# Softmax scaling moved from the exponentials to the P times V result, with 1/sum spread over partitions by a matmul

## The chip, the cores and the metric

The kernel runs on one core of a Trainium2 chip. The metric is device time in microseconds of one execution. Three runs of the kernel before took 1103.80, 1105.23 and 1111.07 us, median 1105.23 us.

## The reference

A macaron block over x of shape (16, 256, 128), all in f32: a feed-forward with 8 experts and top-1 routing, attention, and the same feed-forward again, each on a layer norm of x and each added to x:

```
x = x + 0.5 * ffn(layernorm(x))
x = x + attn(layernorm(x))
x = x + 0.5 * ffn(layernorm(x))

# attn: 16 heads of 64, T = 256, rotary positions on q and k
attn = softmax(einsum('bhqd,bhkd->bhqk', q, k) * scale, axis=-1)
out  = einsum('bhqk,bhkd->bhqd', attn, v)
out  = out.transpose(0, 2, 1, 3).reshape(B, T, H * hd) @ Wo
```

The softmax divides each row of exponentials by its sum over the keys. The sum belongs to one (batch, head, query), so it can be divided out of the 256 probabilities of a query, or out of its 64 outputs.

## The kernel before

Three stages follow one another: the first feed-forward (until about 170 us), attention (until about 945 us), the second feed-forward. Attention walks over 16 batches (b). A batch has two halves of 4 slots; each slot takes one pair of heads, g = 0 to 7 (NP = 8). So there are 128 pairs. All engines run their own hand-ordered program, and semaphores that count up join them.

A pair passes through three slots, as a software pipeline. `behind(b, g, lag)` names the pair that is `lag` slots older. In slot g:

- **PE** (`pe_slot`): the scores of pair g (L805, four matmuls, two 64-row halves of the array, into banks 0 to 3); then the four transposes of E of the older pair g-1, head x=0 (`pe_turn_e`, L814, into bank 4); an extra piece A; the four transposes of head x=1, into the same bank 4; an extra piece B; P times V of pair g-2 (`pe_pv`, L827); in some slots an extra piece C. The extra pieces prepare the next half: projections of x by Wq, Wk, Wv (L786), transposes of q and k (L794), the output projection by Wo of the batch before (L833), and the turning of x (L780). In s=1 of each half A, B and C are projections; in s=2 of the first half A and B are the two Wo products; in s=2 of the second half A and B are projections.
- **ACT** (`act_batch`): copies the turned head 0 of g-1 from bank 4 to ET (L973), four exponentials of pair g with their row sums (L980, `total`), the copy of head 1 of g-1, in some slots copies of V (L958), and the copy of the P times V result of g-2 from bank 5 to OT (`act_ot`, L968).
- **DVE** (`dve_slot`): row maxima of pair g (L1072), rotary products (`dve_rope`, L1055 and L1058) or copies of turned q and k (`dve_qk`, L1065), then `dve_recip`: the reciprocal of the four sums (L1078) and the scaling of E of head x=0 (L1082, two instructions), then more rotary products.
- **POOL** (`pool_batch`): the scaling of E of head x=1 (`pool_prob`, L1188, two instructions) and, in s=1 and s=2, the sums of the rotary products (`pool_rot`, L1181). In batch 0 also indirect gathers for the first feed-forward (L752).

E holds query rows on partitions, so 1/sum is a per-partition scalar there. After P times V the result is turned: bank 5 holds the head's 64 output rows (two heads on 128 partitions) by 256 queries. P times V sends its product to columns 0 to 255 of bank 5; columns 256 to 511 are unused. Head x goes to partitions 64x to 64x+63, so each matmul of `pe_pv` uses one 64-column half of the array, and the two heads alternate.

A program statement `pe.matmul` on f32 data stands in the trace as two MATMUL and two LDWEIGHTS records; a transpose as one of each. The projections of L786 are f32r, one record each.

Of the kernel before, what the change touches and what calls it, by code (L numbers as in the profile page):

```python
# [26 lines left out]
P = 128  # L27
# [58 lines left out]
def macaron_kernel(nc, x, wq, wk, wv, wo, wr, br, w1, b1, w2, b2, consts, out):  # L86
# [9 lines left out]
    with ExitStack() as ctx:  # L96
# [60 lines left out]
        total = sb("total", [P, 2, 2, QT])  # L157
        recip = sb("recip", [P, 2, 2, QT])
        E = sb("E", [P, 2, 2, QT, SEQ])
# [94 lines left out]
        recip_set = sem("recip_set")  # L254
        dve_prob_set = sem("dve_prob_set")
        pool_prob_set = sem("pool_prob_set")
        et_mm = sem("et_mm")
# [502 lines left out]

        T_BANK, PV_BANK, LAST_WO_BANK = 4, 5, 7
        NP = HEADS // 2
        REST_AT = 1 + PT // 4
# [45 lines left out]
        def pe_turn_e(pe, b, g, x):  # L809
            pe.wait_ge((dve_prob_set, pool_prob_set)[x], NP * b + g + 1)  # L810
            wait(pe, et_set, HEADS * b + 2 * g + x)
            for kt in range(QT):
                for t in range(QT):
                    mm = pe.transpose(bank[T_BANK][:, kt * SEQ + t * P:kt * SEQ + (t + 1) * P],  # L814
                                      E[:, g % 2, x, t, kt * P:(kt + 1) * P], ident)
            mm.then_inc(et_mm, 1)

        def pe_pv(pe, b, g):
            half, j = g // PAIRS, g % PAIRS
            pe.wait_ge(et_set, HEADS * b + 2 * g + 2)  # L820
            if j == 0:
                pe.wait_ge(v_set, 4 * b + 2 * half + 2)
            wait(pe, ot_set, NP * b + g)
            for kt in range(QT):
                for x in range(2):
                    i = 2 * j + x
                    mm = pe.matmul(bank[PV_BANK][HEAD * x:HEAD * x + HEAD, 0:SEQ], V[:, half, kt, i * HEAD:(i + 1) * HEAD],  # L827
                                   ET[g % 2][:, x, kt * SEQ:(kt + 1) * SEQ], start=(kt == 0), stop=(kt == QT - 1))
            mm.then_inc(pv_mm, 1)

        def pe_wo(pe, t, at, col=0):
# [131 lines left out]

        def act_ot(act, b, g):
            act.wait_ge(pv_mm, NP * b + g + 1)
            if g == 0:
                wait(act, wo_mm, QT * b)
            act.activation(OT[:, g, :], bank[PV_BANK][:, 0:SEQ], ACT.Copy).then_inc(ot_set, 1)  # L968

# [15 lines left out]
        def act_batch(act, b, first=False, last=False):  # L985
            for half in range(2):
                for s in range(PAIRS):
# [13 lines left out]
                    if not (first and g < 2):  # L1001
                        act_ot(act, *behind(b, g, 2))
                    if s == 3 and half == 0:
# [9 lines left out]
        def attention_scalar(act):  # L1013
# [13 lines left out]
            act_et(act, BATCH - 1, NP - 1, 1)  # L1027
            act_ot(act, BATCH - 1, NP - 2)
            turned_out(act, ffn[1], 2)
            turned_out(act, ffn[1], 3)  # L1030
            act_ot(act, BATCH - 1, NP - 1)

# [42 lines left out]
        def dve_recip(dve, b, g):  # L1075
            p = g % 2
            dve.wait_ge(exp_set, NP * b + g + 1)
            dve.reciprocal(recip[:, p, :, :].rearrange("p x t -> p (x t)"),  # L1078
                           total[:, p, :, :].rearrange("p x t -> p (x t)")).then_inc(recip_set, 1)
            dve.wait_ge(recip_set, NP * b + g + 1)  # L1080
            for t in range(QT):
                ins = dve.tensor_scalar(E[:, p, 0, t, :], E[:, p, 0, t, :], recip[:, p, 0, t:t + 1], None, ALU.mult)  # L1082
            ins.then_inc(dve_prob_set, 1)

# [19 lines left out]
        def dve_slot(dve, b, half, s, first, last, rest):  # L1104
# [19 lines left out]
            elif s == 2 and half == 0:  # L1124
                if not first:
                    dve_wo(dve, b - 1, 0, 6)
                    dve_wo(dve, b - 1, 1, 7)
                if not last:
                    dve_xn(dve, b + 1)
            elif s == 3 and half == 0:  # L1130
                if not first:
                    dve_measure(dve, b - 1)
                if not last:
                    dve_x_lo(dve, b + 1)
            if rest and half == 1 and s >= 2:
                dve_rest(dve, b, 2 * (s - 2))
                dve_rest(dve, b, 2 * (s - 2) + 1)
# [14 lines left out]
        def attention_vector(dve):  # L1152
# [14 lines left out]
            with dve.Fori(REST_AT, BATCH - 1) as b:  # L1167
                dve_batch(dve, b)
            dve_batch(dve, BATCH - 1, last=True)
            dve.wait_ge(ffn[1].measured, TILES - QT)  # L1170
            route(dve, ffn[1], 1, 0)
# [11 lines left out]

        def pool_prob(pool, b, g):
            p = g % 2
            pool.wait_ge(recip_set, NP * b + g + 1)
            for t in range(QT):
                ins = pool.tensor_scalar(E[:, p, 1, t, :], E[:, p, 1, t, :], recip[:, p, 1, t:t + 1], None, ALU.mult)  # L1188
            ins.then_inc(pool_prob_set, 1)

        def pool_batch(pool, b, first=False, last=False):
            for half in range(2):
                for s in range(PAIRS):
                    g = PAIRS * half + s
                    tau = 2 * b + half + 1
                    prep = not (last and half == 1)
                    if not (first and g < 1):
                        pool_prob(pool, *behind(b, g, 1))
                    if first:
# [6 lines left out]
        def attention_gpsimd(pool):  # L1206
# [5 lines left out]
            for b in range(1, BATCH):  # L1212
                pool_batch(pool, b, last=b == BATCH - 1)
            pool_prob(pool, BATCH - 1, NP - 1)

# [106 lines left out]
```

## Time and profile before

| | |
|---|---|
| median of 3 runs | 1105.23 us |
| profiled execution, its own time | 1110.59 us |
| its span | 1108.8 us |
| mean granted TensorE clock | 0.948 |
| PE busy | 969.4 us, 87% |
| DVE busy | 851.2 us, 77% |
| ACT busy | 561.0 us, 51% |
| POOL busy | 554.2 us, 50% |

Busy time of PE is modelled: matmuls are pipelined and the end of one overlaps the start of the next. The chain of waits is the sequence of work that ended last, each piece followed back to what released it; time of an engine that stands on it counts toward the end, time of an engine beside it does not. PEld is the weight load of TensorE, which overlaps PE.

### The profile page before, as it was taken

The page shows a single profiled execution, that of the slowest core. Times are in us where ns is not written, and L with a number is a line of the kernel's source. Part 1 is how long each engine was busy: PE and PEld are TensorE (multiplying, and loading weights), DVE is VectorE, ACT ScalarE, POOL GpSimd, SP SyncE. Part 2 cuts the span into 40 slices and gives each one's busy share as a digit, 9 for nine tenths or more (in the row PEclk, how much of TensorE's full clock was granted, in tenths as well). Part 3 has the DMA queues.
Part 4 walks back from the last instruction along what each step waited for, and adds up shares of the span by engine and source line. Part 5 has one row for each costly group of instructions (what it writes and reads, how often), then busy time and mean ns, then how long its engine had stood idle before and what let it go on. Part 6 is the DMA issues. An engine that isn't in the chain of part 4 may idle for free.

```text
span 1108.8 us, 23871 instructions
## 1 busy us (share of the span) xinstructions
PE 969.4 (87%) x6449; PEld 711.3 (64%) x6450; DVE 851.2 (77%) x2176; ACT 561.0 (51%) x1719; POOL 554.2 (50%) x526
## 2 busy tenths in 40 slices
PE   3479997789999998999999999999999996679984
PEld 3469985566666665665666666666666564669873
DVE  7557797888888987788877888878878873567775
ACT  1223333566666665666566566565656664223321
POOL 0571414875555654546555565555655551460372
PEclk9679998999999998999999999999999996679997
DMA  9832321000000000000000000000000000032224
GB/s 232 254 94 63 89 56 22 20 11 1 0 0 0 1 0 0 1 0 0 0 0 0 0 0 0 0 0 0 0 0 0 0 1 1 29 84 66 67 77 136
DMA packets 52966, 36.16 MB, mean 33 GB/s; under 512 B 8736, under 2 KB 47680, under 8 KB 52928
## 3 DMA queue, kind: packets, MB, share of 16 engines
q1 hardware_dynamic: 48576, 26.80, 9.5%
q0 software_dynamic: 4352, 8.94, 2.6%
q8 instruction: 13, 0.21, 0.1%
q14 instruction: 25, 0.20, 0.1%
HBM read 19.95 MB, written 15.77 MB: 32 GB/s over the span
## 4 chain that ended last, share of the span: by engine, by line
PE 60%; DVE 15%; ACT 9%; issue 9%; POOL 5%; DMA 2%; DVEq 1%; ACTq 0%; SPq 0%; POOLq 0%
PE bank L814 10%; PE bank L827 9%; PE bank L786 8%; PE bank L805 8%; PE bank L368 5%; PE bank L833 5%; PE bank L347 5%; ACT E L980 4%; PE bank L357 3%; PE bank L794 3%; ACT ET L973 2%; DVE negmax L1072 2%; DVE rot_u L1055 2%; DVE E L1082 2%; DVE rot_w L1058 2%
## 5 line engine op out<-in xcount | busy, mean ns | idle before, releaser
L1188 POOL TENSOR_SCALAR E<-E,recip 128x256 f32<-128x256 f32 x256 | 248.3, 979 | 242.1 <-DVE recip L1078 242.1
L980 ACT ACTIVATE E<-bank,negmax 128x256 f32<-128x256 f32 x512 | 234.7, 477 | 11.7 <-DVE negmax L1072 10.0
L1181 POOL TENSOR_TENSOR w_raw<-rot_u,rot_w 128x512 f32<-128x512 f32 x128 | 163.4, 1279 | 115.5 <-DVE rot_w L1058 113.0
L814 PE MATMUL bank<-con,E 128*128 128x128 f32 x1024 | 168.7, 288 | 36.0 <-ACT w_raw L973 15.1
L1072 DVE TENSOR_REDUCE negmax<-bank 128x2 f32<-128x512 f32 x256 | 164.0, 681 | 34.1 <-PE bank L805 32.0
L814 PEld LDWEIGHTS bank<-con,E 128*128 128x128 f32 x1024 | 109.8, 142 | 113.5 <-issue 36.7
L1082 DVE TENSOR_SCALAR E<-E,recip 128x256 f32<-128x256 f32 x256 | 150.0, 627 | 4.5
L805 PE MATMUL bank<-qk 64*128 64x256 f32 x1024 | 145.2, 402 | 0.3 <-DVE qk L1065 0.3
L639 DVE TENSOR_SCALAR shared<-bank,b_col 128x128 f32<-128x128 f32 x384 | 108.2, 344 | 38.1 <-PE bank L357 33.9
L973 ACT ACTIVATE w_raw<-bank 128x512 f32<-128x512 f32 x128 | 77.5, 605 | 113.5 <-PE bank L814 113.5
L973 ACT ACTIVATE ET<-bank 128x512 f32<-128x512 f32 x128 | 77.7, 607 | 107.8 <-PE bank L814 107.8
L465 ACT ACTIVATE shared<-bank 128x512 f32<-128x512 f32 x96 | 57.3, 597 | 132.8 <-PE bank L347 131.4
L805 PEld LDWEIGHTS bank<-qk 64*128 64x128 f32 x1024 | 88.2, 186 | 50.5 <-issue 37.7
L1065 DVE COPY qk<-bank 128x512 f32<-128x512 f32 x128 | 87.4, 687 | 33.6 <-PE bank L794 33.6
L368 PE MATMUL bank<-W,shared 128*128 x768 | 102.7, 277 | 6.7 <-DVE shared L639 6.3
L786 PE MATMUL bank<-w_hi,xT_hi 128*128 128x512 f32 x192 | 94.1, 490 | 16.6 <-DVE rot_w L1058 14.4
L980 ACT ACTIVATION_READ_ACCUMULATOR E<-bank,negmax 128x1 f32 x512 | 108.1, 211 | 0.0
L723 POOL DMA_INDIRECT grouped_x<-XN,place x64 | 64.4, 1007 | 83.3 <-DVE place L599 64.7
L368 PEld LDWEIGHTS bank<-W,shared 128*128 128x128 f32 x768 | 93.3, 192 | 9.3 <-issue 9.2
L1055 DVE TENSOR_TENSOR rot_u<-bank,con 128x512 f32<-128x512 f32 x128 | 87.1, 681 | 11.5 <-PE bank L786 11.3
L752 POOL DMA_INDIRECT XN<-grouped_y,place x48 | 46.4, 966 | 88.5 <-DMA grouped_y<-Y 75.6
L1058 DVE TENSOR_TENSOR rot_w<-bank,con 128x512 f32<-128x512 f32 x128 | 86.6, 677 | 0.0
(112 smaller groups left out, 1571.8 us busy)
## 6 DMA issues: line engine op xcount, KB each, us to landing
grouped_y<-Y SPq DMA_DIRECT2D x72, 64.0 KB, 1.6
XG<-grouped_x SPq DMA_DIRECT2D x48, 64.5 KB
XG<-grouped_x SPq DMA_DIRECT2D x48, 64.0 KB
X<-in_x SPq DMA_DIRECT2D x4, 512.0 KB, 6.9
out<-X SPq DMA_DIRECT2D x8, 256.0 KB, 4.3
grouped_x<-blank SPq DMA_DIRECT2D x1, 1548.0 KB, 20.3
grouped_x<-blank SPq DMA_DIRECT2D x1, 1536.0 KB, 8.9
E<-in_w SPq DMA_DIRECT2D x1, 1024.0 KB, 16.9
```

The costliest lines, as they stand in the source:

```text
L368: mm = pe.matmul(bank[5 + p][:, 0:D], HT[:, p, c, :], W2[:, bass.ds(e2 * (FC * D) + c * D, D)], start=(c == 0), stop=(c == FC - 1))
L786: mm = pe.matmul(bank[at][:, :], xs[:, t * P:(t + 1) * P], ws[:, 2 * kind + half, :], start=(a == 0), stop=(a == 2))
L805: mm = pe.matmul(bank[2 * p + x][:, t * SEQ:(t + 1) * SEQ], qk[rows, half, j, 0, t * P:(t + 1) * P], qk[rows, half, j, 1, :], start=True, ...
L814: mm = pe.transpose(bank[T_BANK][:, kt * SEQ + t * P:kt * SEQ + (t + 1) * P], E[:, g % 2, x, t, kt * P:(kt + 1) * P], ident)
L973: act.activation(ET[g % 2][:, x, :], bank[T_BANK][:, :], ACT.Copy).then_inc(et_set, 1)
L980: ins = act.activation(E[:, p, x, t, :], bank[2 * p + x][:, t * SEQ:(t + 1) * SEQ], ACT.Exp, bias=negmax[:, p, x, t:t + 1], accum_out=tota ...
L1055: dve.tensor_tensor(rot_u[:, pb, :].rearrange("p (h d) -> p h d", d=HEAD), src.rearrange("p (h d) -> p h d", d=HEAD), table(kind, 0, t).un ...
L1058: dve.tensor_tensor(rot_w[:, pb, :].rearrange("p (h j d) -> p h j d", j=2, h=HALF)[:, :, ::-1, :], src.rearrange("p (h j d) -> p h j d", j ...
L1072: dve.tensor_reduce(negmax[:, p, x, :], bank[2 * p + x][:, :].rearrange("p (t s) -> p t s", t=QT), AX.X, ALU.max, negate=True).then_inc(ma ...
L1082: ins = dve.tensor_scalar(E[:, p, 0, t, :], E[:, p, 0, t, :], recip[:, p, 0, t:t + 1], None, ALU.mult)
L1181: pool.tensor_tensor(rot[:, m // QT, m % QT, :], rot_u[:, m % 2, :], rot_w[:, m % 2, :], ALU.add).then_inc(rot_set, 1)
L1188: ins = pool.tensor_scalar(E[:, p, 1, t, :], E[:, p, 1, t, :], recip[:, p, 1, t:t + 1], None, ALU.mult)
```

## The change

E is left unscaled. The reciprocals go to `recip` in another order (parity, t, x). After P times V of a pair, PE makes four more matmuls into columns 256 to 511 of bank 5: the stationary operand is one column of `recip` repeated 64 times, the moving operand is the identity, so that 64 partitions each hold the 128 reciprocals of the queries along the free axis. ACT copies this half bank to a tile `spread` (a view of XG, alternating) instead of copying the P times V result, and DVE multiplies the P times V result in PSUM by `spread` into OT. The scaling of E on DVE and on POOL goes.

```diff
         def pe_turn_e(pe, b, g, x):
-            pe.wait_ge((dve_prob_set, pool_prob_set)[x], NP * b + g + 1)
+            pe.wait_ge(exp_set, NP * b + g + 1)
...
         def pe_pv(pe, b, g):
...
+            pe.wait_ge(recip_set, NP * b + g + 1)
             wait(pe, ot_set, NP * b + g)
...
             mm.then_inc(pv_mm, 1)
+            for t in range(QT):
+                for x in range(2):
+                    mm = pe.matmul(bank[PV_BANK][HEAD * x:HEAD * x + HEAD, SEQ + t * P:SEQ + (t + 1) * P],
+                                   recip[:, g % 2, t, x:x + 1].to_broadcast([P, HEAD]), ident, start=True, stop=True)
+            mm.then_inc(spread_mm, 1)
...
-        def act_ot(act, b, g):
-            act.wait_ge(pv_mm, NP * b + g + 1)
-            if g == 0:
-                wait(act, wo_mm, QT * b)
-            act.activation(OT[:, g, :], bank[PV_BANK][:, 0:SEQ], ACT.Copy).then_inc(ot_set, 1)
+        def act_spread(act, b, g):
+            act.wait_ge(spread_mm, NP * b + g + 1)
+            wait(act, ot_set, NP * b + g - 1)
+            act.activation(spread[g % 2][:, :], bank[PV_BANK][:, SEQ:2 * SEQ], ACT.Copy).then_inc(spread_out, 1)
...
         def dve_recip(dve, b, g):
             p = g % 2
             dve.wait_ge(exp_set, NP * b + g + 1)
-            dve.reciprocal(recip[:, p, :, :].rearrange("p x t -> p (x t)"),
-                           total[:, p, :, :].rearrange("p x t -> p (x t)")).then_inc(recip_set, 1)
-            dve.wait_ge(recip_set, NP * b + g + 1)
-            for t in range(QT):
-                ins = dve.tensor_scalar(E[:, p, 0, t, :], E[:, p, 0, t, :], recip[:, p, 0, t:t + 1], None, ALU.mult)
-            ins.then_inc(dve_prob_set, 1)
+            wait(dve, spread_mm, NP * b + g - 1)
+            dve.reciprocal(recip[:, p, :, :].rearrange("p t x -> p x t"), total[:, p, :, :]).then_inc(recip_set, 1)
+
+        def dve_ot(dve, b, g):
+            dve.wait_ge(pv_mm, NP * b + g + 1)
+            dve.wait_ge(spread_out, NP * b + g + 1)
+            if g == 0:
+                wait(dve, wo_mm, QT * b)
+            dve.tensor_tensor(OT[:, g, :], bank[PV_BANK][:, 0:SEQ], spread[g % 2][:, :], ALU.mult).then_inc(ot_set, 1)
...
+            if not (first and g < 2):
+                dve_ot(dve, *behind(b, g, 2))
...
-        def pool_prob(pool, b, g):
-            p = g % 2
-            pool.wait_ge(recip_set, NP * b + g + 1)
-            for t in range(QT):
-                ins = pool.tensor_scalar(E[:, p, 1, t, :], E[:, p, 1, t, :], recip[:, p, 1, t:t + 1], None, ALU.mult)
-            ins.then_inc(pool_prob_set, 1)
```

The call of `dve_ot` stands at the end of a slot's chain of work on DVE, after the second rotary product or its like and ahead of the next slot's maxima. `act_spread` stands where `act_ot` stood.

## Rows read from the trace of the kernel before

**Rows 1.** The page, busy time by engine, and shares of the chain of waits by engine.

```profile
PE 969.4 (87%) x6449; PEld 711.3 (64%) x6450; DVE 851.2 (77%) x2176; ACT 561.0 (51%) x1719; POOL 554.2 (50%) x526
PE 60%; DVE 15%; ACT 9%; issue 9%; POOL 5%; DMA 2%; DVEq 1%; ACTq 0%; SPq 0%; POOLq 0%
```

**Rows 2.** Stretches: window: us, busy us (instructions) by engine, clock, DMA share, GB/s.

```profile
245.00:900.00 655.00, 620.15 (x4184) 418.81 (x4180) 538.08 (x1065) 404.74 (x1318) 363.20 (x341) 0.99 0.00 0
603.11:648.74 45.63, 43.49 (x295) 29.36 (x296) 37.10 (x71) 28.35 (x93) 25.57 (x25) 1.00 0.00 0
900.00:950.00 50.00, 36.47 (x207) 25.73 (x206) 22.04 (x76) 25.59 (x70) 10.04 (x10) 0.74 0.00 1
```

**Rows 3.** Chain of waits inside one batch, 597 to 650 us: start us, us, what.

```profile
603.11 0.60 PE bank L814 x4
603.73 0.60 ACT ET L973
604.38 0.66 PE bank L814 x4
605.04 0.44 PE bank L794 x4
605.48 1.01 PE bank L827 x8
606.49 1.06 PE bank L805 x8
...
619.25 1.79 PE bank L833 x16
```

**Rows 4.** Idle time of PE by releaser, 245 to 900 us: total us, times, longest.

```profile
PE bank L814 <- ACT w_raw L973: 12.2, 28, 4.2
PE bank L786 <- DVE rot_w L1058: 11.9, 14, 0.9
PE bank L814 <- ACT ET L973: 7.0, 28, 0.3
PE bank L833 <- DVE rot_w L1058: 0.8, 3, 0.3
```

**Rows 5.** Timeline of s=2, second half: start us, us, instruction [idle before <-releaser].

```profile
504.91 1.14 PE L805 MATMUL bank<-qk 64*128 64x256 f32 x8
505.70 0.67 DVE L1058 TENSOR_TENSOR rot_w<-bank,con 128x512 f32<-128x512 f32 x1
506.30 1.27 DVE L1072 TENSOR_REDUCE negmax<-bank 128x2 f32<-128x512 f32 x2
508.82 0.50 PE L786 MATMUL bank<-w_hi,xT_hi 128*128 128x512 f32 x1 [0.85 <-DVE rot_w L1058]
```

**Rows 6.** Groups by line and shape, whole span: busy us, mean ns | idle before.

```profile
L1188 POOL TENSOR_SCALAR E<-E,recip 128x256 f32<-128x256 f32 x256 | 248.3, 979 | 242.1 <-DVE recip L1078 242.1
L1082 DVE TENSOR_SCALAR E<-E,recip 128x256 f32<-128x256 f32 x256 | 150.0, 627 | 4.5
L1047 DVE TENSOR_TENSOR xT_lo<-bank,xT_hi 128x256 fp32r<-128x256 f32 x16 | 6.8, 424 | 22.8 <-ACT xT_hi L962 22.8
L968 ACT ACTIVATE shared<-bank 128x256 f32<-128x256 f32 x128 | 49.4, 386 | 51.6 <-PE bank L827 51.6
L827 PEld LDWEIGHTS bank<-ET,V 128*64 128x64 f32 x512 | 31.6, 138 | 23.0 <-issue 11.9 <-ACT w_raw L973 0.4
```

**Rows 7.** Timeline of PE's weight loads (PEld) for P times V, one pair.

```profile
532.10 0.63 PEld L827 LDWEIGHTS bank<-ET,V 128*64 128x64 f32 x8
```

**Rows 8.** Chain of waits of batch 0, 172 to 250 us, by line, and its first E scaling.

```profile
by line: ACT E L980 12.3%; issue 11.4%; DVE E L1082 11.1%; PE bank L814 8.5%; PE bank L786 7.5%; POOL w_raw L1181 6.5%; PE bank L833 4.7%; PE bank L827 4.4%; DVE rot_u L1055 4.3%; PE bank L805 4.2%; PE bank L794 4.0%; DVE rot_w L1058 4.0%; 
188.41 2.00 POOL E L1188 x2
```

**Rows 9.** Timeline of the last batch's end: one E scaling, one P times V.

```profile
927.44 0.84 DVE L1082 TENSOR_SCALAR E<-E,recip 128x256 f32<-128x256 f32 x2
936.86 1.98 PE L827 MATMUL bank<-ET,V 128*64 128x256 f32 x8
```

More of the change, by code:

```diff
@@ L157, in macaron_kernel @@
         total = sb("total", [P, 2, 2, QT])
-        recip = sb("recip", [P, 2, 2, QT])
+        recip = sb("recip", [P, 2, QT, 2])
         E = sb("E", [P, 2, 2, QT, SEQ])
@@ L254, in macaron_kernel @@
         recip_set = sem("recip_set")
-        dve_prob_set = sem("dve_prob_set")
-        pool_prob_set = sem("pool_prob_set")
+        spread_mm = sem("spread_mm")
+        spread_out = sem("spread_out")
         et_mm = sem("et_mm")
@@ L761, in macaron_kernel @@
         T_BANK, PV_BANK, LAST_WO_BANK = 4, 5, 7
+        spread = tuple(XG[:, :, :].rearrange("p r d -> p (r d)")[:, k * SEQ:(k + 1) * SEQ] for k in range(2))
         NP = HEADS // 2
@@ L1001, in act_batch @@
                     if not (first and g < 2):
-                        act_ot(act, *behind(b, g, 2))
+                        act_spread(act, *behind(b, g, 2))
                     if s == 3 and half == 0:
@@ L1027, in attention_scalar @@
             act_et(act, BATCH - 1, NP - 1, 1)
-            act_ot(act, BATCH - 1, NP - 2)
+            act_spread(act, BATCH - 1, NP - 2)
             turned_out(act, ffn[1], 2)
             turned_out(act, ffn[1], 3)
-            act_ot(act, BATCH - 1, NP - 1)
+            act_spread(act, BATCH - 1, NP - 1)
         def dve_xn(dve, b, first=False):
@@ L1169, in attention_vector @@
             dve_batch(dve, BATCH - 1, last=True)
+            dve_ot(dve, BATCH - 1, NP - 2)
+            dve_ot(dve, BATCH - 1, NP - 1)
             dve.wait_ge(ffn[1].measured, TILES - QT)
@@ L1196, in pool_batch @@
                     prep = not (last and half == 1)
-                    if not (first and g < 1):
-                        pool_prob(pool, *behind(b, g, 1))
                     if first:
@@ L1213, in attention_gpsimd @@
                 pool_batch(pool, b, last=b == BATCH - 1)
-            pool_prob(pool, BATCH - 1, NP - 1)
         def blank_rows(sp, k):
```

## The prediction

> **What bounds the kernel now.** I read the page first, for busy time and for the chain of waits by engine: PE is busy 87% of the span and holds 60% of the chain, DVE 77% and 15% [rows 1]. Such shares are means over stages, so I then cut the span. The change touches attention alone, 128 pairs of heads. In its steady part, 245 to 900 us, PE is busy 620.15 of 655 us and DVE 538.08; the granted clock is 0.99 [rows 2]. One batch, measured from a transpose of E to the same one a batch later (603.11 to 648.74 us), takes 45.63 us, of which PE is busy 43.49 and DVE 37.10 [rows 2].
>
> The chain inside that batch shows how the time is strung together [rows 3]. Transposes of head 0, the ACT copy out of bank 4, transposes of head 1, an extra piece, P times V (1.01 us for 8 records), scores (1.06 us), and again. The one link here that is not PE, the 0.60 us ACT copy, is there because both heads use bank 4, and the change leaves that. Six of the eight slots read like this. The other two, s=1 and s=2 of the second half, have DVE on the chain; the gap there is in [rows 5]: the scores end at 504.91 + 1.14 = 506.05, but the maxima start at 506.30 because DVE is still in a rotary product (505.70 + 0.67), and PE waits before a projection at 508.82 for DVE.
>
> PE's idle time in the steady part says the same from the other side: 655 - 620.15 = 34.9 us in 14.35 batches, 2.4 us a batch. By releaser, 19.2 us of it are the ACT copies of bank 4 and 11.9 us the rotary products of DVE [rows 4]. No row there names a scaled E: PE does not wait for the scaling on DVE or on POOL in this stretch. **PE is the bound, and whatever is put into its program between P times V and the next scores lengthens every slot.**
>
> **What the change removes.** On POOL two instructions of 979 ns a pair [rows 6]. Nobody on the chain waits for them in the steady part, so they are worth nothing there; POOL sits idle 242.1 us before them. On DVE two instructions of 627 ns a pair, 1.25 us [rows 6]. The transposes of E now wait for the exponentials instead; by [rows 4] that wait was already over.
>
> **What it adds.** DVE: one 128x256 product of PSUM and SBUF. The nearest row is the subtraction of L1047, same shape and operands, 424 ns [rows 6]. So DVE is relieved by 1.25 - 0.42 = 0.83 us a pair. The reciprocal keeps its four elements. ACT: a copy of the same 128x256 shape, 386 ns [rows 6], so nothing, except that it starts one spread later; behind it in ACT's queue stands the next slot's copy of bank 4, which waits for PE's transposes after the scores (1.06 us later), so that is covered.
>
> PE: four program matmuls a pair, 8 records, stationary 128x64, moving 128 columns. No such record exists before, so I bound it.
> - Nearest: P times V, also 8 records, same 64-column halves alternating, same loads, but 256 moving columns: 1.01 us [rows 3]. Half the columns give 0.505 us.
> - Low end: four transposes of 128 columns back to back take 0.44 us [rows 3]; two halves side by side, each with two records for each of two matmuls, is the same column count. 0.43.
> - High end: the Wo product has 128 moving columns over the full array, 16 records in 1.79 us [rows 3], 0.112 us a record; if the halves didn't run side by side, 8 records cost 0.89 us.
> - Below zero is excluded: it is more work in order on the bound engine.
>
> I take 0.50, by the row that has the same halves and the same weights.
>
> The weight loads are the doubt. In P times V, 8 loads of 64 columns cover 0.63 us [rows 7]. Its streaming, twice the columns of my low end, is 0.86 us; the two in a row would make 1.49 us, and it takes 1.01, so they overlap. With half the streaming, loads could set the pace: 0.63 us instead of 0.50, inside my bounds. The Trainium skill (TensorE: Matmul & The Clock Gate, The mechanism) says that a weight load overlaps matmuls in flight only when it goes to other rows of the array. Both halves here use all 128 rows, so by that rule the spread would cost loads and streaming one after the other, 0.63 + 0.43 = 1.06 us; the trace of P times V speaks against it.
>
> **Which of it lands on the path.** A steady batch has 8 spreads, 8 x 0.50 = +4.0 us. Back comes what DVE's lateness cost. In s=2 of the second half the maxima start 0.25 us after the scores; with the spread in PE and less work in DVE they start at once [rows 5]. The wait at 508.82 stays for its larger part: scores end, maxima (1.27), rotary product (two of 0.6), projection is a chain of its own and ends later than PE's transposes. I take 0.3 us a batch as relief; the most that could come is all PE idle, 2.4 us. So +3.7 us a batch, and 14 batches (1 to 14) give +52 us.
>
> Batch 0 gains: there POOL gathers and DVE stretch, and the E scaling on DVE is 11.1% of the 78 us chain, 8.7 us, plus 2.0 us on POOL [rows 8]. Against these 10.7 stand six spreads (3.0) and six products (2.5): -5.2. Something else will be next, so I take -4. The last batch: P times V takes 1.98 us near its end, at a mean clock of 0.74 [rows 9, 2], so two spreads cost 1.0 each there; about five more cost 0.5; three scalings of 0.84 us are replaced by three products of 0.42: 2.0 + 2.5 - 1.2, about +3.
>
> Sum: 52 - 4 + 3 = **+51 us**. Against the profiled execution's own 1110.59 us that is 1161.6; the median of the runs lies 5.4 us lower, so I forecast 1105.2 + 51 = **1156 us**.
>
> **New waits.** DVE now stands at the end of each slot waiting for ACT's copy of the spread, with the next maxima queued behind, and ACT's exponentials behind those. Counting from the end of P times V: spread 0.50, copy 0.39, product 0.42, two handovers of 0.05 make 1.41 us. The next scores end at 0.50 + 1.06 = 1.56 us. So it is covered by 0.15 us where no projection follows P times V (four slots a batch), by 0.9 or more elsewhere. PE's wait for `recip_set` in P times V concerns a pair two slots old, and its wait for OT a product a slot old: both long over. `recip` waits for an old spread: over too.
>
> **Rivals.**
> 1. *DVE's new wait decides* (0.13). If the spread's copy is held up on ACT or the handovers are longer by some 0.2 us, the maxima are late by up to one product, 0.4 us, in three or four slots: 14 x 3 x 0.4 = +17, so 1173 us. For it: the cover is only 0.15 us. Against it: late maxima first eat the time that ACT spends on the copy of bank 4 before its exponentials.
> 2. *Spread at the full-array price* (0.10). 0.89 us: 14 x (7.1 - 0.3) = +95, 1200 us. For it: nothing proves that a stationary operand that repeats one column loads like V. Against it: P times V would take 1.79 us by that reckoning and takes 1.01.
> 3. *Loads and streaming in a row* (0.03). 1.06 us: 14 x 8.2 = +115, about 1219 us. This is what the skill's rule would give; P times V speaks against it, as said.
> 4. *More relief than I count* (0.10). Low price and all of PE's idle time gone: 14 x (3.44 - 2.4) = +15, less 1, so 1119 us. Against it: over half of that idle time ends with the bank 4 copies, which stay.
> 5. *Faster* (0.04). The place is the same, PE between P times V and the scores. If the four matmuls slide into the pipeline's tail for 0.2 us and PE's 2.4 us of waits all go, 14 x (1.6 - 2.4) = -11, with batch 0's -5: 1089 us. It decides below 0.25 us a spread, where 14 x (8 x 0.25 - 2.4) - 5 is -11. P times V, at 0.126 us a record, and the transposes, at 0.11, give no sign of that.
>
> That E's scaling was already hidden is no rival but part of the forecast. Between my case (0.60: 1135 to 1172) and rival 4 the time can land within 1% of before, 11 us, which is what a measurement of this kernel can tell from no change: 0.05. Faster by over 1%: 0.04. Slower by over 1%: 0.91. **The range** reaches down towards rival 4 and up past rival 1 towards the full-array price, with about one chance in ten left out at either end: 1126 to 1190 us.
>
> **What the changed profile would show.** A spread group on PE of 1024 records with chain pieces of about 0.50 us after each P times V; a batch of about 49.3 us instead of 45.6; PE busy share up, to 95% or more in the steady part; DVE busy in a batch down by some 6.6 us from 37.10 and POOL by 15.7 from 25.57; the product at 0.42 us; DVE's wait before the maxima still put down to the scores. If DVE waits for ACT's spread copy and the maxima follow late, rival 1. If a steady batch takes less than 46 us, I am wrong about who bounds it. The prediction falls above all if the spread costs much more or less than half a P times V, since 14 batches multiply it by 8: each 0.1 us is 11 us in the end.

## The result, and the profile after

The changed kernel takes 1150.72 us in the median of 4 runs (1148.85 to 1154.70), beside 1106.58 us for the kernel before; the ratio is 1.040, with a 95% interval of 1.035 to 1.045. So it is 44 us slower. The profiled execution took 1149.55 us with a span of 1147.7 us, 38.9 us longer than the profiled span before. That is less than the 44 us between the medians, since the execution profiled before lay 4.0 us above its median and the one of the changed kernel 1.2 us below.

The page of the changed kernel, busy time by engine and the shares of the chain of waits, against [rows 1]:

```profile
PE 1018.7 (89%) x7473; PEld 773.8 (67%) x7474; DVE 750.4 (65%) x2048; ACT 569.5 (50%) x1719; POOL 307.5 (27%) x270
PE 71%; DVE 9%; issue 6%; ACT 6%; POOL 4%; DMA 2%; DVEq 1%; ACTq 0%; SPq 0%; POOLq 0%
```

DVE lost 100.8 us of work and POOL 246.7, and the kernel became slower: PE gained 49 us of busy time, and its share of the chain rose from 60% to 71%. Stretches of the changed kernel, columns as in [rows 2], the long steady one and one batch:

```profile
250.00:900.00 650.00, 619.24 (x4720) 440.81 (x4721) 421.32 (x889) 387.40 (x1235) 132.87 (x104) 1.00 0.00 0
602.80:651.62 48.82, 46.87 (x358) 33.36 (x359) 31.19 (x64) 29.07 (x93) 10.22 (x8) 1.00 0.00 0
```

A batch takes 48.82 us instead of 45.63. Where the time goes is read from the chain of waits inside a batch of the changed kernel, against [rows 3]; L834 is the spread, L829 P times V, L806 the scores, L787 a projection, L815 the transposes of E:

```profile
620.76 0.60 PE bank L815 x4
621.38 0.60 ACT ET L979
621.99 0.05 issue
622.03 0.66 PE bank L815 x4
622.69 0.44 PE bank L795 x4
623.13 1.01 PE bank L829 x8
624.14 0.44 PE bank L834 x8
624.58 1.06 PE bank L806 x8
```

Every piece has the length it had, and between P times V and the scores there is one more, of 0.44 us. The copy out of bank 4 still costs its 0.60.

Each batch has one subtraction into `xT_lo` on DVE, so the starts of this instruction divide the attention stage into batches. The groups of this line, before and after (x count: min/median/max ns, first and last start us), and its second start in each timeline:

```profile
L1047 DVE TENSOR_TENSOR xT_lo<-bank,xT_hi x16: 423/425/425, 173.6 to 859.5; 128x256 fp32r<-128x256 f32 x16
210.68 0.42 DVE L1047 TENSOR_TENSOR xT_lo<-bank,xT_hi 128x256 fp32r<-128x256 f32 x1 [2.23 <-ACT xT_hi L962]
```

```profile
L1053 DVE TENSOR_TENSOR xT_lo<-bank,xT_hi x16: 423/424/425, 173.6 to 895.3; 128x256 fp32r<-128x256 f32 x16
204.97 0.42 DVE L1053 TENSOR_TENSOR xT_lo<-bank,xT_hi 128x256 fp32r<-128x256 f32 x1 [2.25 <-ACT xT_hi L969]
```

Between the first and the second start lies most of batch 0; from the second to the last are 14 periods; the rest goes to the end of the span. The same reading for all kernels, "steady" being the most frequent distance of two starts:

| us | first to second | second to last (14) | steady batch | last to end |
|---|---|---|---|---|
| before | 37.1 | 648.9 | 45.63 | 249.3 |
| changed | 31.3 | 690.3 | 48.82 | 252.4 |
| E unscaled, no spread | 30.5 | 639.2 | 45.31 | 245.0 |
| E scaled, spread added | 37.5 | 688.8 | 48.81 | 254.1 |
| DVE's scaling left out | 37.0 | 640.9 | 45.31 | 245.2 |
| POOL's scaling left out | 31.8 | 640.1 | 45.32 | 247.8 |
| spread twice | 32.1 | 739.1 | 52.31 | 256.2 |
| spread turned | 30.8 | 669.7 | 47.27 | 250.9 |
| spread turned, early | 31.0 | 648.0 | 45.51 | 251.0 |
| head 0 scaled on ACT | 34.7 | 642.1 | 45.38 | 249.0 |
| and head 1 in batch 0 | 31.3 | 639.9 | 45.37 | 248.2 |

From before to changed: -5.8 in batch 0, +41.4 in the 14 periods, +3.1 to the end, together +38.7 of the 38.9 us between the spans. Two executions of one kernel can differ by some 2 us in the last column: a second profile of the changed kernel has 254.3 there.

The 14 periods are not all steady ones. Before, the first four take 46.2 to 47.7 us and the fifth 52.0, and DVE has more to do in them than the 37.10 us of [rows 2]; the third, in the view of DVE alone (window: us, DVE busy us, clock, DMA share, GB/s):

```profile
304.60:350.80 46.20, 39.60 (x80) 1.00 0.00 0
```

### The profile page after: what moved, and what is told of

The parts are those of the page before. It is cut to its first block, busy times and chain, and to the rows that moved or that the text cites. A ratio compares the mean times of both kernels' runs of the same rounds, so it can differ in the third digit from the quotient of the medians.

```text
span 1147.7 us, 25945 instructions
## 1 busy us (share of the span) xinstructions
PE 1018.7 (89%) x7473; PEld 773.8 (67%) x7474; DVE 750.4 (65%) x2048; ACT 569.5 (50%) x1719; POOL 307.5 (27%) x270
## 4 chain that ended last, share of the span: by engine, by line
PE 71%; DVE 9%; issue 6%; ACT 6%; POOL 4%; DMA 2%; DVEq 1%; ACTq 0%; SPq 0%; POOLq 0%
PE bank L787 11%; PE bank L815 11%; PE bank L829 11%; PE bank L806 10%; PE bank L368 5%; PE bank L840 5%; PE bank L347 5%; PE bank L834 5%; PE bank L357 3%; ACT ET L979 2%; PE bank L795 2%; ACT w_raw L979 2%; POOL grouped_x L723 2%; DVE negmax L1078 2%; POOL results L740 1%
## 5 line engine op out<-in xcount | busy, mean ns | idle before, releaser
L815 PE MATMUL bank<-con,E 128*128 128x128 f32 x1024 | 168.6, 288 | 31.2 <-ACT w_raw L979 18.3
L815 PEld LDWEIGHTS bank<-con,E 128*128 128x128 f32 x1024 | 109.7, 142 | 109.2 <-issue 46.6
L806 PE MATMUL bank<-qk 64*128 64x256 f32 x1024 | 145.3, 402 | 0.3 <-DVE qk L1071 0.3
L1085 DVE RECIPROCAL recip<-total 128x4 f32<-128x4 f32 x128 | 22.8, 178 | 180.3 <-PE bank L834 173.5
L806 PEld LDWEIGHTS bank<-qk 64*128 64x128 f32 x1024 | 88.3, 186 | 40.1 <-issue 32.4
L787 PE MATMUL bank<-w_hi,xT_hi 128*128 128x512 f32 x192 | 93.2, 486 | 13.5 <-DVE rot_w L1064 10.9
L974 ACT ACTIVATE XG<-bank 128x256 f32<-128x256 f32 x128 | 49.3, 385 | 80.3 <-PE bank L834 80.3
L834 PE MATMUL bank<-con,recip 128*64 128x128 f32 x1024 | 79.0, 276 | 0.0
```

The lines of the kernel that those rows point to most:

```text
L787: mm = pe.matmul(bank[at][:, :], xs[:, t * P:(t + 1) * P], ws[:, 2 * kind + half, :], start=(a == 0), stop=(a == 2))
L806: mm = pe.matmul(bank[2 * p + x][:, t * SEQ:(t + 1) * SEQ], qk[rows, half, j, 0, t * P:(t + 1) * P], qk[rows, half, j, 1, :], start=True, ...
L834: mm = pe.matmul(bank[PV_BANK][HEAD * x:HEAD * x + HEAD, SEQ + t * P:SEQ + (t + 1) * P], recip[:, g % 2, t, x:x + 1].to_broadcast([P, HEAD ...
```

## The experiments

**The changed kernel again**, on the chip of the next three kernels, so that they can be set against it.

> The changed kernel itself, so that the other runs of this set can be set against it on the same chip. Expected 1151 us, 1.04 of the kernel before.

Measured: 1151.37 us, ratio 1.040 (1.035 to 1.044).

**One half alone: E unscaled, no spread.**

```diff
-            pe.wait_ge((dve_prob_set, pool_prob_set)[x], NP * b + g + 1)
+            pe.wait_ge(exp_set, NP * b + g + 1)
...
-                ins = dve.tensor_scalar(E[:, p, 0, t, :], E[:, p, 0, t, :], recip[:, p, 0, t:t + 1], None, ALU.mult)
...
-                ins = pool.tensor_scalar(E[:, p, 1, t, :], E[:, p, 1, t, :], recip[:, p, 1, t:t + 1], None, ALU.mult)
```

> The kernel before with the scaling of E left out on DVE and POOL and nothing put in its place, so the attention output is not divided by the sums: half of the change alone. Theory (the change is a cost on PE plus a small relief, and the two add): the relief is what is left when the spread's cost is taken off the measured +44 us. 16 batches x 8 spreads x 0.44 us is 56 us, about 58 with the two at low clock, so this kernel should take about 1107 - 14 = 1093 us, most of the gain in batch 0 (about 8 us) and 0.55 us in each steady batch. Rival (the scaling of E was hidden everywhere, and the spread costs less than its chain pieces): 1106 us. Second rival (DVE and POOL held PE more than its waits show): under 1080 us.

Measured: 1089.77 us, ratio 0.984 (0.979 to 0.988). The relief is 18 us, 4 more than expected. A steady batch takes 45.31 us, 0.32 less than before: in the steady part the scaling of E was almost wholly hidden. Most of the relief lies elsewhere: 6.6 us in batch 0, 9.7 in the 14 periods, of which the nine steady ones hold only 2.9 and the first five, where DVE has more to do, 6.8, and 4.3 from the last start to the end. From here the changed kernel is 48.82 - 45.31 = 3.51 us a batch away, which is 8 x 0.44.

**The other half alone: E scaled as before, and the spread matmuls added, with nobody using them.**

```diff
             mm.then_inc(pv_mm, 1)
+            for t in range(QT):
+                for x in range(2):
+                    mm = pe.matmul(bank[PV_BANK][HEAD * x:HEAD * x + HEAD, SEQ + t * P:SEQ + (t + 1) * P],
+                                   recip[:, g % 4, x, t:t + 1].to_broadcast([P, HEAD]), ident, start=True, stop=True)
+            mm.then_inc(spread_mm, 1)
...
-            act.wait_ge(pv_mm, NP * b + g + 1)
+            act.wait_ge(spread_mm, NP * b + g + 1)
```

> The kernel before with E scaled as it was, and the four spread matmuls put in behind P times V; nobody uses their result, ACT's copy of P times V waits for them, and the reciprocals have four buffers so that no wait of DVE comes in. The other half of the change alone. Theory (PE in order, 0.44 us a spread, nothing to hide it): +56 us, 1160 to 1165 us, at or above the changed kernel by the relief of about 10 us. Rival (some of the spread hides in PE's waits for DVE's rotary products): under 1150 us.

Measured: 1153.74 us, ratio 1.041 (1.036 to 1.045), which is neither range, nearer to the rival's. A steady batch takes 48.81 us, the same as the changed kernel's 48.82. The two halves don't add: -0.32 and +3.18 alone, +3.19 together. This fits one time being used twice: what PE lost to DVE in s=2 of the second half is either given back by less work on DVE or filled by the spread. Once the spread is in, taking the scaling off DVE and POOL is worth nothing in a steady batch. Over the whole, -17.9 and +46.1 alone against +43.7 together.

**Four buffers for the reciprocals.** A wait that had not been foreseen heads DVE's waits in the changed kernel (engine, line, waited for: total us, times, longest):

```profile
DVE recip L1085 <- PE bank L834: 173.5, 116, 3.7
DVE shared L1092 <- ACT XG L974: 26.7, 36, 11.7
```

The reciprocals of pair g go to the buffer of pair g-2, whose spread stands in the same slot of PE, behind P times V. So `dve_recip` waits for a spread of its own slot, with the second rotary product, DVE's product and the next maxima behind it.

```diff
-        recip = sb("recip", [P, 2, QT, 2])
+        recip = sb("recip", [P, 4, QT, 2])
...
-                                   recip[:, g % 2, t, x:x + 1].to_broadcast([P, HEAD]), ident, start=True, stop=True)
+                                   recip[:, g % 4, t, x:x + 1].to_broadcast([P, HEAD]), ident, start=True, stop=True)
...
-            wait(dve, spread_mm, NP * b + g - 1)
-            dve.reciprocal(recip[:, p, :, :].rearrange("p t x -> p x t"), total[:, p, :, :]).then_inc(recip_set, 1)
+            wait(dve, spread_mm, NP * b + g - 3)
+            dve.reciprocal(recip[:, g % 4, :, :].rearrange("p t x -> p x t"), total[:, p, :, :]).then_inc(recip_set, 1)
```

> The changed kernel with four buffers for the reciprocals instead of two. The wait of DVE's reciprocal for the spread of the pair two older (173.5 us in total, 116 times, not foreseen) goes. Theory (that wait lies beside PE's work, since DVE has some 0.4 us to spare in a slot): 1151 us, no change beyond 3 us. Rival (it holds the second rotary product, the DVE product and the next maxima, and through them PE's projection in s=2 of the second half): 0.3 us or more in a batch, so 5 us or more faster, and PE's waits for rotary products shrink from 8.5 us to under 4.

Measured: 1152.76 us (1152.30 to 1153.32) beside 1151.37 for the changed kernel on the same chip; a steady batch 48.82 us. DVE's waits in this kernel:

```profile
DVE shared L1092 <- ACT XG L974: 83.7, 52, 11.7
DVE rot_u L1061 <- PE bank L787: 46.1, 28, 3.7
DVE negmax L1078 <- PE bank L806: 38.1, 70, 1.8
```

The 173.5 us are gone and DVE waits elsewhere, for ACT's copy of the spread, for projections, for scores. It is time that DVE has to spare: the steady batch is the same with and without this wait.

**The spread issued twice.**

```diff
-            for t in range(QT):
+            for t in (0, 1, 0, 1):
```

> The changed kernel with the four spread matmuls issued twice, to the same place. Theory (each spread is paid in full): 128 x 0.44 = +56 us on the changed kernel, 1207 us, a steady batch 48.8 + 3.5 = 52.3 us. Rival (a part of the first spread's cost is a drain or a switch that a second in a row doesn't pay): under 1190 us.

Measured: 1203.40 us, ratio 1.087 (1.082 to 1.092). A steady batch 52.31 us, +3.49: 0.436 us for each further spread. The first costs as much as the second, so no drain or switch is in its price.

**The spread turned.** POOL writes each reciprocal 64 times and PE turns that by two transposes.

```diff
-                for x in range(2):
-                    mm = pe.matmul(bank[PV_BANK][HEAD * x:HEAD * x + HEAD, SEQ + t * P:SEQ + (t + 1) * P],
-                                   recip[:, g % 2, t, x:x + 1].to_broadcast([P, HEAD]), ident, start=True, stop=True)
+                mm = pe.transpose(bank[PV_BANK][:, SEQ + t * P:SEQ + (t + 1) * P], rep[:, g % 2, t, :], ident)
...
+        def pool_rep(pool, b, g):
...
+            pool.tensor_copy(rep[:, g % 2, :, :].rearrange("p t (x d) -> p t x d", x=2),
+                             recip[:, g % 2, :, :].unsqueeze(3).to_broadcast([P, QT, 2, HEAD])).then_inc(rep_set, 1)
```

> The changed kernel with another spread: POOL, idle most of the time, writes the reciprocals out 64 times each (one copy of 128x256 a pair, into Y), and PE turns that by two transposes of 128 columns instead of four f32 matmuls. Same place on PE. Theory (the spread costs its records, 0.11 us each): 2 instead of 8 half-array records, 0.22 instead of 0.44 us, so 128 x 0.22 = 28 us less: 1123 us. Rival (POOL's writes slow DVE or come late and PE waits for them): 1150 us or more, with PE waiting for POOL.

Measured: 1126.99 us, ratio 1.017 (1.013 to 1.022), 24 us less than the changed kernel where 28 were expected. A steady batch is 1.55 us shorter, not 1.76; the kernel that spreads over the full array, below, shows why.

**Turned and early.** The two transposes go ahead of the transposes of E of head 1, and ACT's copy of the spread waits for P times V.

```diff
+            if not (first and g < 2):
+                pe_spread(pe, *behind(b, g, 2))
             if started:
                 pe_turn_e(pe, *behind(b, g, 1), 1)
...
-            act.wait_ge(spread_mm, NP * b + g + 1)
+            act.wait_ge(pv_mm, NP * b + g + 1)
```

> As the kernel with the turned spread, but PE does the two transposes ahead of the transposes of E of head 1, where in four of eight slots it waits some 0.25 us for ACT's copy out of bank 4; ACT's copy of the spread then waits for P times V. Theory (PE's time counts only where it does not wait): four of eight spreads vanish, and a fifth in s=2 of the second half, where PE waits for a rotary product: 14 to 18 us less than with the turned spread behind P times V, 1105 to 1110 us, level with the kernel before. Rival (the place doesn't matter, or the two extra transposes delay the second copy of bank 4 by as much as they cost): 1123 us.

Measured: 1105.32 us in 10 runs, ratio 0.998 (0.996 to 1.000): as fast as the kernel before. Against the turned spread it is 22 us less, where 14 to 18 were expected. A steady batch takes 45.51 us, 0.20 over the one with no spread at all. Its chain of waits, in a slot without a wait for bank 4 and in one with it (L837 is the spread, L817 the transposes of E), and from the timeline ACT's copy out of bank 4 in the second slot:

```profile
607.30 0.70 PE bank L789 x3
608.00 0.22 PE bank L837 x2
608.22 0.51 PE bank L817 x4
...
619.88 0.44 PE bank L797 x4
620.32 0.22 PE bank L837 x2
620.53 0.03 issue
620.57 0.66 PE bank L817 x4
```

```profile
619.92 0.60 ACT L985 ACTIVATE ET<-bank 128x512 f32<-128x512 f32 x1 [1.26 <-PE bank L817]
```

In the second, PE transposes q and k (L797) and then the spread while ACT copies. The copy ends at 620.52 and the spread at 620.53, and head 1 follows: the 0.22 us lie where PE waited for ACT. So one and the same result costs 3.5 us a batch as f32 matmuls behind P times V and 0.2 us as transposes in PE's gaps.

**The spread over the full array.** POOL writes the reciprocals out, and two f32 matmuls of 128 columns, 4 records, take the place of four over halves, 8 records.

```diff
-                for x in range(2):
-                    mm = pe.matmul(bank[PV_BANK][HEAD * x:HEAD * x + HEAD, SEQ + t * P:SEQ + (t + 1) * P],
-                                   recip[:, g % 2, t, x:x + 1].to_broadcast([P, HEAD]), ident, start=True, stop=True)
+                mm = pe.matmul(bank[PV_BANK][:, SEQ + t * P:SEQ + (t + 1) * P], rep[:, g % 2, t, :], ident, start=True, stop=True)
```

> The changed kernel with reciprocals written out by POOL as for the turned spread, but spread by two f32 matmuls over the full array (4 records, 128 columns each) instead of four over halves (8 records). Theory (two halves run side by side, so that a record costs 0.11 us on the full array and 0.055 on a half): 0.44 us again, a steady batch 48.8 us, 1150 us. Rival (the number of records sets the price): half, a steady batch 47.1 us, 1125 us.

Measured: 1160.96 us, ratio 1.049 (1.046 to 1.052), worse than both expectations. The chain of this kernel (L835 is the spread, L831 P times V, L789 a projection, L808 the scores), and of the turned one at the same place:

```profile
599.73 0.64 PE bank L835 x4
600.37 1.06 PE bank L808 x8
...
611.73 0.64 PE bank L835 x4
612.37 0.69 PE bank L789 x3
```

```profile
607.33 0.37 PE bank L835 x2
607.70 1.06 PE bank L808 x8
```

Half the records cost 0.64 us instead of 0.44, so it isn't the number of records. Four full-array records at the 0.112 us of the Wo product [rows 3] make 0.45, as much as eight half-array ones, which run two side by side. The other 0.20 is read as a change of the array's layout, from the 64-column halves of P times V to 128 columns. Where a projection follows, that cost has only moved: the projection takes 0.69 instead of the 0.89 that it takes behind a half-array spread (in the changed kernel at 606.68 us). Where the scores follow, which use 64-row halves, they take 1.06 either way, and the change is paid twice. Three of eight slots are of that kind, five of the other: 8 x 0.64 - 5 x 0.20 = 4.1 us, and the batch is 49.47 - 45.31 = 4.16 us over the one without spread. The turned spread's 0.37 is 0.22 plus the same change: 8 x 0.37 - 5 x 0.20 = 1.96, measured 1.96. That two kernels come out by the same reckoning is what supports it. The Trainium skill (TensorEngine Tiling (Array Packing), Key Properties) says that changing the tiling mode drains TensorE. The traces agree with a cost at such a change, of 0.15 to 0.20 us a time.

**Which scaling held what.** One run leaves out DVE's two instructions and keeps POOL's, one the other way round.

```diff
-            pe.wait_ge((dve_prob_set, pool_prob_set)[x], NP * b + g + 1)
+            pe.wait_ge((exp_set, pool_prob_set)[x], NP * b + g + 1)
```

> The kernel before with DVE's scaling of E (head 0) left out, POOL's kept: the output of half the heads is not divided. It splits the 18 us of relief. Theory (DVE's queue carries it): a steady batch 45.31 us, and 1092 to 1095 us in all, with batch 0 at 31 to 33 us. Rival (POOL's scaling carries it): 1103 us or more, batch 0 above 35 us.

Measured: 1096.76 us, ratio 0.991 (0.988 to 0.993), 2 us above the expected range. The steady batch is as expected, 45.31 us. Batch 0 is not: 37.0 us, no gain at all.

> The kernel before with POOL's scaling of E (head 1) left out, DVE's kept: the output of the other half of the heads is not divided. Theory: DVE keeps its two instructions but at 0.42 instead of 0.63 us, as nothing of POOL stands beside them; a steady batch 45.4 to 45.6 us, batch 0 down by 2 to 3 us, 1100 to 1104 us in all. Rival (POOL's part is the larger): under 1096 us.

Measured: 1097.10 us, ratio 0.991 (0.988 to 0.994), 3 us below the expected range. Batch 0 takes 31.8 us, 5.3 less where 2 to 3 were expected. A steady batch takes 45.32 us, under the expected 45.4 to 45.6: leaving out either half is enough there. DVE's scaling gets shorter when POOL's is gone; the group of the kernel without POOL's scaling, 473 ns against the 627 of [rows 6], and the spread of its durations (ns min/median/max):

```profile
L1081 DVE TENSOR_SCALAR E<-E,recip 128x256 f32<-128x256 f32 x256 | 110.6, 473 | 4.5
L1081 DVE TENSOR_SCALAR E<-E,recip x256: 339/352/1097, 188.0 to 913.0; 128x256 f32<-128x256 f32 x128
```

What holds batch 0 stands in POOL's timeline of the kernel without DVE's scaling:

```profile
188.03 1.84 POOL L1183 TENSOR_SCALAR E<-E,recip 128x256 f32<-128x256 f32 x2 [3.34 <-DVE recip L1077]
190.03 1.01 POOL L751 DMA_INDIRECT XN<-grouped_y,place  x1 [0.16 <-issue]
191.35 0.95 POOL L751 DMA_INDIRECT XN<-grouped_y,place  x1 [0.31 <-issue]
192.31 2.52 POOL L1176 TENSOR_TENSOR w_raw<-rot_u,rot_w 128x512 f32<-128x512 f32 x2
194.80 1.83 POOL L1183 TENSOR_SCALAR E<-E,recip 128x256 f32<-128x256 f32 x2
```

One slot of POOL is 194.80 - 188.03 = 6.8 us with gaps of no more than 0.31: scaling, two gathers, two rotary sums. The chain of waits stays on POOL from 188.03 to 203.40. POOL is the bound there, and the scaling is over a quarter of its work.

The sizes need care, because TensorE's clock differs in this stretch. PE stands idle while POOL works (it is busy 4.21 of the 7 us from 194 to 201 in the kernel before), and after that the granted clock is 1.2 instead of 2.4 GHz for a while. The stretch from 201 to 208 us before, without DVE's scaling and without POOL's, columns as in [rows 2], and the chain without DVE's scaling (L813 the transposes of E, L793 those of q and k, L826 P times V, L785 projections):

```profile
201.00:208.00 7.00, 4.55 (x24) 3.22 (x24) 5.80 (x11) 2.90 (x10) 5.94 (x7) 0.76 0.08 20
201.00:208.00 7.00, 5.18 (x22) 3.42 (x23) 1.47 (x3) 2.44 (x10) 6.05 (x7) 0.62 0.08 21
201.00:208.00 7.00, 6.52 (x45) 4.69 (x46) 4.49 (x10) 5.20 (x17) 4.15 (x5) 1.00 0.16 49
```

```profile
201.59 1.81 POOL E L1183 x2
203.44 1.12 PE bank L813 x4
204.56 0.85 PE bank L793 x4
205.41 1.91 PE bank L826 x8
207.32 2.65 PE bank L785 x6
```

At full clock these four pieces of PE take 0.66, 0.44, 1.01 and 1.61 us, so the low clock costs this kernel 2.8 us in batch 0; the same sum over the chain of the kernel before gives 1.5. An estimate with that taken off: batch 0 would take 35.6 us before, 34.2 without DVE's scaling and 31.8 without POOL's, so they are worth at most 1.4 and 3.8 us, and the rest is clock. (At most, since near 175 us too the clock was lower before: 0.50 from about 174 to 180 us, against 0.72 without DVE's scaling.) The fall of the clock near 200 us stands in all four profiles with 34.7 us or more in batch 0, and in none of those with less. That it follows from PE's waiting for POOL is likely, but not shown.

**Head 0 scaled on ACT.** This takes the relief and leaves PE's program as it was.

```diff
+        def act_prob(act, b, g):
+            p = g % 2
+            act.wait_ge(recip_set, NP * b + g + 1)
+            for t in range(QT):
+                ins = act.activation(E[:, p, 0, t, :], E[:, p, 0, t, :], ACT.Copy, scale=recip[:, p, 0, t:t + 1])
+            ins.then_inc(act_prob_set, 1)
...
                         act_et(act, *behind(b, g, 1), 1)
+                    act_prob(act, b, g)
```

> The kernel before with E of head 0 scaled on ACT (two copies with the reciprocal as scale, behind the second copy out of bank 4) instead of on DVE; POOL keeps head 1, and there is no spread. Theory (the relief comes from DVE's queue, and PE pays nothing): a steady batch 45.3 us as without any scaling, against 45.63, and most of the gain of batch 0, since ACT has room (busy 28 of 45.6 us, plus 8 x 0.95): 1092 to 1098 us, faster than both kernels. Rival (ACT's late scaling holds PE's transposes of head 0 of the next slot, or POOL's scaling and gathers are what holds batch 0): 1104 us or more.

Measured: 1099.25 us in 6 runs, ratio 0.993 (0.990 to 0.995), just above the expected range, faster than both kernels. A steady batch takes 45.38 us; batch 0 takes 34.7, most of its gain still missing, as POOL still scales there. It is 2.3 us less than in the kernel without DVE's scaling, though DVE and POOL do the same work in both. What differs is the granted clock, 0.97 here and 0.62 there from 201 to 208 us.

**And head 1 on ACT in batch 0.**

```diff
                     act_prob(act, b, g)
+                    if first and g < NP - 1:
+                        act_prob_1(act, b, g)
...
-                    if not (first and g < 1):
+                    if not first:
                         pool_prob(pool, *behind(b, g, 1))
```

> The kernel before with E of head 0 scaled on ACT throughout, and in batch 0 head 1 too; POOL scales head 1 from the last pair of batch 0 on. Theory (batch 0 is held by POOL's queue, in which scaling, two gathers and two rotary sums of a slot take 6.8 us in a row): with the scaling out of that queue batch 0 takes 31 to 32 us as where POOL scales nothing, against 34.7 us with POOL scaling head 1 there, and the whole is 3 us shorter than that kernel: about 1096 us. Rival (ACT is then late itself in batch 0, where two more copies stand behind its exponentials): 1099 us or more.

Measured: 1096.24 us in 6 runs (1091.66 to 1096.40) against 1109.72 for the kernel before on the same chip, ratio 0.989 (0.985 to 0.992). Batch 0 takes 31.3 us, as expected. This is the fastest kernel of the case that computes all of the reference.

## Why the prediction was right, and where it was not

**PE as the bound: shown.** The steady batch grew from 45.63 to 48.82 us, and doubling the spread adds 3.49 more. PE's busy share in the steady part is 619.24 of 650 us, 95%, as forecast. That idle time of PE named no scaled E [rows 4] was the right reading for a steady batch: the scaling is worth 0.32 us there, and nothing once the spread is in. PE still stands idle 48.82 - 46.87 = 1.95 us a batch, so more relief (rival 4) didn't come.

**The price of a spread: mis-sized.** The step took 0.50 us, half of a P times V, between 0.43 and 0.89. It measured 0.44, the low end, that is four 128-column transposes' worth. Halving P times V halved a part of its 1.01 us that doesn't scale with columns: twice 0.44 leaves 0.13, and the full-array and turned runs show changes of layout costing 0.15 to 0.20. The spread has the layout of P times V and pays none. That P times V pays its 0.13 for the same reason is argued, not shown. The error is 8 x 0.06 x 14 = 6.7 us, the largest of those that can be named. It is not the whole account, although the medians grew by 44 us and the forecast was +51. The profiled spans, which the forecast was built on, grew by 38.9, 12 less than forecast: 10.6 in the 14 periods, 1.8 in batch 0. That the medians lie closer is chance: the two profiled executions stood on opposite sides of their medians, by 4.0 and 1.2 us.

**Loads and streaming in a row (rival 3): refuted.** Eight loads and eight matmuls of all 128 rows pass in 0.44 us, and eight more in the same (the spread issued twice). The rule of the Trainium skill (TensorE: Matmul & The Clock Gate, The mechanism), that a load overlaps matmuls in flight only in other rows, would ask for 1.06 by the prediction's rows; the measurement decides against it here. The full-array price (rival 2) falls with the same number, as does the faster case, which needed less than 0.25.

**The relief: right size, for a steady batch.** Forecast 0.3 us, measured 0.32 for scaling left out alone. In the changed kernel the sum 8 x 0.44 - 0.32 = 3.2 gives the right 3.19. But the step took 0.3 us for all 14 periods. In the first five, where DVE has more to do, PE lost more to it (6.8 us with the scaling left out alone), and part of the spread fills that time: the 14 periods grew by 41.4 us, not by 14 x 3.19 = 44.7.

**Batch 0: near in number by luck, wrong in reason.** Forecast -4, measured -5.8. The step set 10.7 us of scaling against 5.5 us of spreads and products. With the scaling left out and no spread, batch 0 is 6.6 us shorter, part of that by the clock, and spreads and products add only 31.3 - 30.5 = 0.8: two errors that cancel. And it read 8.7 us of DVE's scaling on the chain as the thing that goes [rows 8], while leaving out DVE's scaling alone gives 0.1 us (at most 1.4 with the clock taken off) and POOL's alone 5.3 (at most 3.8). DVE stood so long on the chain because its scaling was stretched beside POOL's rotary sums (from 192.86 us on). Two scalings before, without and with these sums beside them:

```profile
188.35 0.84 DVE L1082 TENSOR_SCALAR E<-E,recip 128x256 f32<-128x256 f32 x2
193.19 3.08 DVE L1082 TENSOR_SCALAR E<-E,recip 128x256 f32<-128x256 f32 x2
```

POOL's full queue was the cause.

**The last stretch: right in sum, its terms untested.** Forecast +3, measured +3.1. A second profile of the changed kernel gives +5.0, and no run takes the terms of this sum apart, so the agreement says little.

**A new wait called over: wrong, and free.** The prediction said that the reciprocals' wait for an old spread is over. It is the largest wait of DVE, 173.5 us, because the spread two pairs old is issued in the same slot. It cost nothing: four buffers change nothing.

**DVE's wait for ACT's copy (rival 1): there, and covered.** It is 26.7 us in all. (P times V has no projection behind it in three slots of a batch, not in four as the step counted.) In s=2 of the second half the cover is all but used up, as this timeline of the changed kernel shows (scores, DVE's product, maxima):

```profile
613.56 1.14 PE L806 MATMUL bank<-qk 64*128 64x256 f32 x8
614.26 0.41 DVE L1092 TENSOR_TENSOR shared<-bank,XG 128x256 f32<-128x256 f32 x1
614.74 1.29 DVE L1078 TENSOR_REDUCE negmax<-bank 128x2 f32<-128x512 f32 x2
```

The scores end at 614.70 and the maxima start 0.04 us later, with a product of 0.41 us ahead of them.

**Busy times.** DVE's busy time in a batch fell by 5.9 us (37.10 to 31.19), 6.6 forecast; POOL's by 15.4, 15.7 forecast.

## What to carry to other kernels

Work moved from engines with time to spare onto the engine that bounds cost nearly its full length in every turn of this loop (3.2 of 3.5 us), however much the others were relieved; ask first what the bounding engine waits for, by name, and whether the work to be removed is in that list. If such work must go onto the bounding engine, put it into one of its gaps and give it the layout of its neighbours. The relief and the new cost of a change may fill the same gap, so prices measured one by one do not add up.

## What was not expected of the hardware

- A change of TensorE's layout (full array, 64-column halves) costs 0.15 to 0.20 us here: the same two transposes take 0.22 us among transposes and 0.37 behind P times V.
- Writing a reciprocal out 64 times is cheap on POOL. The group of the turned kernel, 399 ns for 128x256 with a repeated operand, against 979 ns for the scaling of the same shape in [rows 6]:

```profile
L1200 POOL COPY Y<-recip 128x256 f32<-128x256 f32 x128 | 51.0, 399 | 378.2 <-PE bank L835 320.7 <-DVE recip L1085 57.5
```

- A stationary operand that repeats one column loads like any other: a load takes 137 ns in the median, one of V 138 in the mean [rows 6], and 0.055 us for each of 8 loads with its matmul.
- DVE's scaling from SBUF to SBUF depends on what POOL does beside it. Without POOL's scaling half of the instructions take up to 352 ns, and the mean of 473 comes from the 62 of 256 beside POOL's rotary sums, which take 862 in the mean. In the kernel before, the 193 beside POOL's scaling alone take 494 in the mean and the 62 beside sums 1044.
